# Graph attention and FFN block: fp32 turns and the gather product, one graph at a time, in two row groups of TensorE

### Which function is being tuned?

```python
x (128 graphs, 64 nodes, 384 features):
    y = layernorm(x)
    q, k, v = y @ Wq + bq, y @ Wk + bk, y @ Wv + bv            # 12 heads of 32
    s = q k^T / sqrt(32) + beta * adj, where adj > 0, else -9e15
    x = x + softmax(s) v                                       # within each graph

    normed = layernorm(x) * g1 + b1
    score = sigmoid(normed @ Wr + br)
    chosen = the 10 nodes of the graph with the lowest score
    attn = attention of all nodes of the graph (q2, k2, v2 from normed) @ Wo + bo
    pooled = sum over nodes of score / (sum of score + 1e-6) * normed
    mix = (normed + score * pooled) @ Wm + bm
    h = x + (attn at the chosen nodes, mix at the others)
    n2 = layernorm(h) * g2 + b2
    out = h + gelu(n2 @ W1 + bf1) @ W2 + bf2                   # hidden 1536
```

### What was edited?

The turns of y, of n2 and of the first attention's probabilities, and the gather and pooling product, were one instruction on all 128 rows of a tile. Now each is two instructions, one for each graph of the tile: rows 0 to 63 and rows 64 to 127 of the array, the two graphs' results in two different PSUM banks. A turn then moves 64 columns of the identity, and a gather product 11 columns of Z, whose columns are now ordered graph by graph. The turns of y and n2 go two tiles at a time: four copies read the two banks in half pairs as before in number and size, and each copy waits until both tiles of the pair are turned. Inside the loop a small fp16 product of 128 rows and 2 columns stands before each pair. The turns of nh and of the second attention's probabilities stay as they are.

```diff
--- before.py
+++ after.py
@@ -27,7 +27,8 @@
 TOPK = 10
 SELN = GB * TOPK
 SROWS = HEADS * TOPK
-ZT = 2 * TOPK + 2
+ZG = TOPK + 1
+ZT = 2 * ZG
 YS, YM, YW = SELN, SELN + 3 * GB, 112
 EPS = 1e-5
 MASKED = -9.0e15
@@ -226,11 +227,19 @@
             return psum[HD * i:HD * i + HD, CX_BANK:CX_BANK + KC, 0:GB * HQ * TOPK].rearrange(
                 "p c (b k) -> p c b k", k=HQ * TOPK)[:, :, :, TOPK * i:TOPK * i + TOPK]
 
+        def turned_half(u, o):
+
+            return bank(o[u // 2][u % 2], width=D).rearrange("p (n c q) -> p c n q", n=2, c=KC)
+
+        def half_pair(dst, u):
+            b = u % 2
+            return dst[:, :, u // 2 * 2:u // 2 * 2 + 2, b * NODES:(b + 1) * NODES]
+
         def gathered(buf):
-            return buf[:, :, :].rearrange("p c (t k) -> p c t k", k=2 * TOPK)
+            return buf[:, :, :].rearrange("p c k -> p (c k)").rearrange("p (x b k) -> p b x k", b=2, k=TOPK)
 
         def pooled(buf, i):
-            return buf[:, :, YS + GB * i:YS + GB * (i + 1)].rearrange("p c (t k) -> p c t k", k=2)
+            return buf[:, :, YS + GB * i:YS + GB * (i + 1)].rearrange("p c (t b) -> p b c t", b=2)
 
         def ctx_head(buf, i):
             return buf[HD * i:HD * i + HD, :].rearrange("p (c b q) -> p c b q", c=KC, q=TOPK)
@@ -241,13 +250,17 @@
                  for h in range(2) for i in range(2)] + [resid[:, :, :].rearrange("p t d -> p (t d)")[:, 0:KC * D]]
 
 
-        T1_BANK, V_BANK, K_BANK, Q_BANK = [1, 2, 4, 5], [0, 3, 4, 5], [1, 5, 0], [3, 2, 4]
+        T1_BANKS, V_BANK, K_BANK, Q_BANK = [(1, 2), (4, 5)], [0, 3, 4, 5], [1, 5, 0], [3, 2, 4]
         S_BANK = 2
         PT_BANK, PV_BANK, T2_BANK, V2_BANK, K2_BANK = [0, 2, 0, 2], [4, 5, 4, 5], [4, 0, 1, 5], [3, 2, 4, 5], [0, 1, 3]
         BC_BANK, GP_BANK, YT_BANK, Q2_BANK, PW_BANK, S2_BANK = 2, 4, 5, 1, 0, 2
-        PT2_BANK, CX_BANK, O_BANK, MIX_BANK, SC_BANK, T3_BANK = 4, 0, 3, [3, 4, 5, 0], [0, 3, 1, 2], [0, 3, 2, 4]
-        gp_all = psum[:, GP_BANK, 0:KC * TILES * ZT].rearrange("p (c t k) -> p c t k", t=TILES, k=ZT)
-        gp_gathered, gp_pooled = gp_all[:, :, :, 0:2 * TOPK], gp_all[:, :, :, 2 * TOPK:ZT]
+        PT2_BANK, CX_BANK, O_BANK, MIX_BANK, SC_BANK, T3_BANKS = 4, 0, 3, [3, 4, 5, 0], [0, 3, 1, 2], [(0, 3), (2, 4)]
+        gp_all = psum[:, GP_BANK:GP_BANK + 2, 0:KC * TILES * ZG].rearrange("p b (x k) -> p b x k", k=ZG)
+        gp_gathered = gp_all[:, :, :, 0:TOPK]
+        gp_pooled = gp_all[:, :, :, TOPK].rearrange("p b (c t) -> p b c t", t=TILES)
+        Z_graph = Z[:, :, :].rearrange("p t (b k) -> p t b k", k=ZG)
+        Z_sel, Z_pool = Z_graph[:, :, :, 0:TOPK], Z_graph[:, :, :, TOPK]
+        iota_graph = iota.rearrange("p (b k) -> p b k", k=TOPK)
         PARTS = 6
         PART = HC // PARTS
 
@@ -654,6 +667,11 @@
                 act.wait_ge(ready, count(g, TILES, t + 1))
                 act.copy(dst[0][:, :, t, :], bank(o, width=D).rearrange("p (c n) -> p c n", c=KC)).then_inc(signal, 1)
 
+            def turned_pair(dst, u, o, ready, g, signal):
+
+                act.wait_ge(ready, count(g, TILES, 2 * (u // 2) + 2))
+                act.copy(half_pair(dst[0], u), turned_half(u, o)).then_inc(signal, 1)
+
             def v_high(g, t):
                 act.wait_ge(s["v_ps"], count(g, TILES, t + 1))
                 act.copy(v_stage[:, 0, t, :].rearrange("p (a w) -> p a w", w=VW)[:, :, 0:HD],
...
@@ -799,7 +817,7 @@
                 act.wait_ge(s["mix_ps"], count(g, TILES, TILES))
                 if more:
                     for t in range(TILES):
-                        transposed(space_t_tiles, t, T1_BANK[t], s["t1_ps"], g + 1, s["yT_hi"])
+                        turned_pair(space_t_tiles, t, T1_BANKS, s["t1_ps"], g + 1, s["yT_hi"])
                 for t in range(TILES):
                     act.wait_ge(s["norm3"], count(g, TILES, t + 1))
                     act.activation(n2[:, t, :], hid[:, t, :], ACT.Identity, bias=norm3[4][:, t, 0:1],
@@ -807,7 +825,7 @@
                     if more:
                         v_high(g + 1, t)
                 for t in range(TILES):
-                    transposed(n2T, t, T3_BANK[t], s["t3_ps"], g, s["n2T_hi"])
+                    turned_pair(n2T, t, T3_BANKS, s["t3_ps"], g, s["n2T_hi"])
                 if first:
                     high(2 * KC)
                     act.wait_ge(s["f1_bias_set"], 4)
@@ -921,6 +939,12 @@
                 dve.tensor_tensor(dst[1][:, :, t, :], bank(o, width=D).rearrange("p (c n) -> p c n", c=KC),
                                   dst[0][:, :, t, :], ALU.subtract).then_inc(signal, 1)
 
+            def low_pair(dst, u, o, ready, g, signal):
+
+                dve.wait_ge(ready, count(g, TILES, u + 1))
+                dve.tensor_tensor(half_pair(dst[1], u), turned_half(u, o), half_pair(dst[0], u), ALU.subtract)\
+                   .then_inc(signal, 1)
+
             def y_stats(g, t):
                 dve.wait_ge(s["x_in"], count(g, 16, 16))
                 stats(t, xin[:, t, :], norm1, s["stats1"])
...
@@ -1086,13 +1110,14 @@
                 steps.settle()
                 steps.done(dve.reciprocal(rsum[:, :], ssum_e[:, :]))
                 steps.done(dve.tensor_scalar(unchosen[:, :], rank[:, :], float(TOPK), None, ALU.is_ge))
-                steps.done(dve.tensor_tensor(Z[:, :, 0:2 * TOPK], iota.unsqueeze(1).to_broadcast([P, TILES, 2 * TOPK]),
-                                             rank[:, :].unsqueeze(2).to_broadcast([P, TILES, 2 * TOPK]), ALU.is_equal))
+                steps.done(dve.tensor_tensor(
+                    Z_sel, iota_graph.unsqueeze(1).to_broadcast([P, TILES, 2, TOPK]),
+                    rank[:, :].unsqueeze(2).unsqueeze(3).to_broadcast([P, TILES, 2, TOPK]), ALU.is_equal))
                 steps.settle()
                 steps.done(dve.tensor_tensor(share[:, :], score[:, :], rsum[:, :], ALU.mult))
                 steps.settle()
                 halves = half.unsqueeze(1).to_broadcast([P, TILES, 2])
-                dve.tensor_tensor(Z[:, :, 2 * TOPK:ZT], halves, share[:, :].unsqueeze(2).to_broadcast([P, TILES, 2]),
+                dve.tensor_tensor(Z_pool, halves, share[:, :].unsqueeze(2).to_broadcast([P, TILES, 2]),
                                   ALU.mult).then_inc(s["z_set"], 1)
                 if first:
                     dve.wait_ge(s["k2_bias_set"], 1)
@@ -1129,7 +1154,7 @@
 
                 steps.done(dve.tensor_tensor(score_m[:, :], score[:, :], unchosen[:, :], ALU.mult))
                 steps.done(dve.tensor_tensor(whole_share[:, :], ssum[:, :], rsum[:, :], ALU.mult))
-                dve.tensor_copy(Y_sel, Z[:, :, 0:2 * TOPK])
+                dve.tensor_copy(Y_sel.rearrange("p t (b k) -> p t b k", k=TOPK), Z_sel)
                 dve.tensor_copy(Y_tiles[:, :, YM:YM + 2], unchosen[:, :].unsqueeze(2).to_broadcast([P, TILES, 2]))
                 steps.settle()
                 steps.done(dve.tensor_tensor(score_g[:, :, :], halves,
...
@@ -1241,7 +1266,7 @@
                     v_low(g + 1, 2)
                     v_low(g + 1, 3)
                 for t in range(TILES):
-                    low(n2T, t, T3_BANK[t], s["n2T_hi"], g, s["n2T_lo"])
+                    low_pair(n2T, t, T3_BANKS, s["n2T_hi"], g, s["n2T_lo"])
                 if first:
                     lows(2 * KC)
                 steps.end()
@@ -1332,19 +1357,33 @@
                 if part == PARTS - 1:
                     last.then_inc(s["f2_ps"], 1)
 
+            def turn_pair(src, t, o, ready, g, signal):
+
+                pe.wait_ge(ready, count(g, TILES, t + 2))
+                if not isinstance(g, int):
+                    pe.matmul(psum[:, o[0], 0:2], ident_h[:, :], ident_h[:, 0:2], start=True, stop=True)
+                for n in range(2):
+                    for c in range(KC):
+                        for b in range(2):
+                            own = slice(b * NODES, (b + 1) * NODES)
+                            col = (n * KC + c) * NODES
+                            last = pe.transpose(psum[:, o[b], col:col + NODES], src[own, t + n, c * P:(c + 1) * P],
+                                                ident[own, own])
+                last.then_inc(signal, 2)
+
             def front_turns(g):
 
-                for t in range(TILES):
-                    if t >= 2 and not (isinstance(g, int) and g == 0):
-                        pe.wait_ge(s["mix_read"], count(g - 1, TILES, t))
-                    turn(y, t, T1_BANK[t], s["y_ready"], g, s["t1_ps"])
+                for t in range(0, TILES, 2):
+                    if t == 2 and not (isinstance(g, int) and g == 0):
+                        pe.wait_ge(s["mix_read"], count(g - 1, TILES, 3))
+                    turn_pair(y, t, T1_BANKS[t // 2], s["y_ready"], g, s["t1_ps"])
 
             def front_values(g):
 
                 for t in range(TILES):
                     if t < 2 and not (isinstance(g, int) and g == 0):
                         pe.wait_ge(s["h_ready"], count(g - 1, TILES, t + 1))
```

(39 more changed lines are left out.)

### What does the profiler show before the change?

The page is one execution under the profiler, slowest core; times in us unless marked ns, Lnnn a source line. Parts: engine busy times, 40 slices in busy tenths (PEclk is TensorE's granted clock), DMA queues, the critical chain, the costliest instruction groups (busy, mean ns, idle before and its releaser), DMA issues.

```text
span 1842.6 us, 46129 instructions
## 1 busy us (share of the span) xinstructions
PE 1785.5 (97%) x18257; PEld 1079.8 (59%) x18257; DVE 1110.0 (60%) x3191; ACT 919.6 (50%) x1665; POOL 727.1 (39%) x991
## 2 busy tenths in 40 slices
PE   6789999999999999999999999999999999999989
PEld 3565655656566565655656565565655656565554
DVE  6765664747656574765747556574765747466450
ACT  4546455454554546355454555545455454545533
POOL 2234344434343433443444433443444344434422
PEclk9779999999999999999999999999999999999999
DMA  5210101001010100101001010100101001010000
GB/s 177 69 39 11 39 20 35 20 14 34 16 39 20 34 10 16 39 20 34 24 11 34 16 39 20 34 15 13 36 20 36 23 11 34 16 39 19 15 14 18
DMA packets 70796, 54.03 MB, mean 29 GB/s; under 512 B 47418, under 2 KB 70548, under 8 KB 70548
## 3 DMA queue, kind: packets, MB, share of 16 engines
q1 hardware_dynamic: 70548, 50.60, 9.7%
HBM read 25.01 MB, written 12.58 MB: 20 GB/s over the span
## 4 chain that ended last, share of the span: by engine, by line
PE 86%; DVE 9%; POOL 2%; issue 2%; ACT 0%; DMA 0%; DVEq 0%; POOLq 0%; SPq 0%; ACTq 0%
PE psum L1263 47%; PE psum L1329 16%; PE psum L1555 5%; PE psum L1521 3%; PE psum L1271 2%; PE psum L1428 2%; PE psum L1453 2%; PE psum L1438 2%; PE psum L1544 2%; POOL x L562 2%; PE psum L1597 1%; DVE x L1005 1%; DVE space_u L994 1%; PE psum L1300 1%; DVE scratch L1080 1%
## 5 line engine op out<-in xcount | busy, mean ns | idle before, releaser
L508 POOL TENSOR_TENSOR hT_lo<-space_g,hT_hi 128x512 f16<-128x512 f32 x192 | 222.2, 1157 | 361.1 <-ACT hT_hi L643 361.1
L1263 PE MATMUL psum<-space_n,w_hi 128*128 128x512 f16 x1152 | 344.6, 381 | 1.6 <-DVE space_n L921 1.6
L500 POOL TENSOR_TENSOR rstd<-ve,minus_half 128x1 f32<-128x1 f32 (+1 forms) x192 | 116.8, 608 | 382.4 <-DVE neg_mean L909 380.5
L1329 PE MATMUL psum<-w_hi,hT_lo 128*128 128x384 f16 x768 | 250.8, 327 | 0.0
L1329 PE MATMUL psum<-w_hi,hT_hi 128*128 128x384 f16 x768 | 250.6, 326 | 0.0
L1329 PE MATMUL psum<-w_lo,hT_hi 128*128 128x384 f16 x768 | 250.5, 326 | 0.0
L1263 PE MATMUL psum<-space_n,w_lo 128*128 128x512 f16 x576 | 218.8, 380 | 0.0
L642 ACT ACTIVATE space_g<-psum,vecs 128x512 f32<-128x512 f32 x192 | 132.1, 688 | 170.6 <-PE psum L1263 170.2
L1263 PEld LDWEIGHTS psum<-space_n,w_hi 128*128 128x128 f16 x1152 | 107.4, 98 | 127.8 <-issue 3.7
L994 DVE TENSOR_TENSOR space_u<-psum,space_u 128x768 f16<-128x768 f32 x64 | 60.8, 951 | 157.9 <-ACT space_u L703 157.9
L985 DVE TENSOR_TENSOR space_p<-psum,mask 128x768 f32<-128x768 f32 x64 | 61.3, 958 | 126.0 <-PE psum L1428 126.0
(11 more groups left out here) (247 smaller groups left out, 4094.1 us busy)
## 6 DMA issues: line engine op xcount, KB each, us to landing
vB<-space_v SPq DMA_DIRECT2D x256, 49.5 KB, 2.0
xin<-x_dram SPq DMA_DIRECT2D x16, 768.0 KB, 4.8
out_dram<-resid SPq DMA_DIRECT2D x64, 192.0 KB, 1.9
hT_hi<-L_ffn_W_dram SPq DMA_DIRECT2D x4, 576.0 KB, 4.0
adj_in<-adj_dram SPq DMA_DIRECT2D x16, 128.0 KB, 4.6
hT_lo<-L_ffn_W_dram SPq DMA_DIRECT2D x3, 576.0 KB, 3.9
hT_hi<-L_gnn_Wv_dram SPq DMA_DIRECT2D x1, 576.0 KB, 5.9
hT_hi<-L_gnn_Wk_dram SPq DMA_DIRECT2D x1, 576.0 KB, 7.0
```

The lines of the kernel that those rows point to most:

```text
L500: steps.done(pl.tensor_tensor(rstd[:, t, :], ve[:, t, :], minus_half[:, 0:n], ALU.pow))
L508: pl.tensor_tensor(hT[1][:, m, :], gel[m % 2][:, :], hT[0][:, m, :], ALU.subtract)\
L1263: last = pe.matmul(o, lhs(k, a), rhs(k, b), start=(n == 0), stop=(n == total_ - 1))
L1329: last = pe.matmul(bank(6 + t % 2, width=D), hT[a][:, m, t * P:(t + 1) * P], w_2[b][:, m, :], start=(n == 0), stop=(n == 3 * HC - 1))
```

### How fast was the old version?

| What | Value |
| --- | --- |
| Time, median of 3 runs (lowest, highest) | 1847.3 us (1847.24, 1849.23) |
| Profiled execution: its own time, its span | 1844.54 us, 1842.6 us |
| Mean granted TensorE clock | 0.983 of full |
| TensorE busy, matmuls (weight loads) | 1785.5 us, 97% (1079.8 us, 59%) |
| VectorE, ScalarE, GpSimd busy | 60%, 50%, 39% |
| Chain of waits: TensorE, VectorE, GpSimd, issue | 86%, 9%, 2%, 2% |
| Turns of y, nh and n2 (576 instructions) | 81.2 us busy |
| Turns of the first attention's probabilities (384) | 51.6 us busy |
| Gather and pooling product (384 records) | 47.7 us busy |

### Faster or slower?

The edit cost 0.66% of the run time.

The changed kernel takes 1863.36 us, the median of 5 runs (1849.24 to 1864.61), against 1847.3 us before (5 runs, 1847.03 to 1852.33): a ratio of 1.0066, 95% interval 1.0046 to 1.0087. It is slower, where the forecast of 1827 us had it faster. The profiled execution was the fastest of the five: 1849.24 us, span 1847.3 us, mean granted clock 0.976. The other four had clocks of 0.967 to 0.971 and took 1859.0 to 1864.6 us. Before, the profiled clock was 0.983.

The account below looks back on a forecast made before the run. TensorE's own time was taken to decide (97% busy, 86% of the chain of waits). 1847 less 38 for turns, plus 14 for array division changes, plus 4 for waits, gave 1827 us; 8 times in 10 between 1793 and 1872.

Parts of the forecast that it names:

- the sum: Whole kernel: 1847 us before, less 38 for turns, plus 14 for array division changes, plus 4 for waits, gives 1827 us.
- The two other outcomes that were priced: Two slower cases for weight loads, about 1905 us and near 1860 us; slower had chance 0.34 in all.
- the loads of two row groups: Rival: half-height loads run one after the other, turns gain nothing, gather doubles (43 us more): about 1905 us; no separate chance.
- a turn's load is not as long as the gather's: Rival claimed the opposite: load as long as the gather's, turns stay at 109 ns, near 1860 us; no separate chance.
- A pair of turns at 60 ns: 48 turns in each of 16 groups: row groups side by side, 49 ns less each, 38 us less.
- the changes of the array's division: Some ten more switches of array tiling in a group, small added matmuls included: 0.9 us a group, 14 us in all.
- The gather without gain: Gather products stay bound by weight loads: two half-height loads side by side still cost 113 ns, no gain.
- Waits given back: Copies wait for two tiles, and weigh already starts just as its operand arrives: 4 us given back.

Follow-up runs that it names:

- the repeat: The changed kernel with no edit, timed again beside new runs of the kernel before: 1857.84 us (10 runs), ratio 1.0050.

### Why was the prediction wrong?

**The main cause: the TensorE clock.** The forecast was 1827 us, 20 us less than before; the kernel took 1863.4 us, 16.1 us more, which lies in the stated range of 1793 to 1872 us but on the other side. The step that failed is a term that the sum did not have: TensorE's clock was taken as given. Cutting the gather and pooling product into one product for each graph halved the columns that it moves (11 for 22) and not its time: a group's gather takes 2.78 us against 2.70 us, since the weight loads set its pace (in the same two row groups it takes 2.79 us with 22 columns). Near the end of that stretch or just behind it the granted clock often falls from 2.4 to 1.2 GHz, and the group in which it does is about 1.6 us longer. With the other graph's columns moved as well, everything else kept, the kernel took 1845.4 us; the changed kernel beside it took 1857.8 us. Those 12.5 us (3 to 18 us when the ten runs of each are resampled) are the halved columns, and the two traces have 1 place with a fall against 8. With the old gather and the new turns the kernel took 1842.3 us, 0.2% less than before.

The traces taken together say the same. The three whose gather moves 22 columns (before, new turns with the old gather, all columns moved) have 3, 2 and 1 falls behind gathers from the second group on, each beginning 3.2 to 3.6 us behind the gather's start. The four that move 11 columns and have nothing else inside the gather (the changed kernel twice, the gather changed alone, and the changed kernel with two more products behind the gather) have 6, 8, 6 and 6, beginning anywhere from 1.8 to 4.1 us behind it, and of these seven traces only they have falls of double length.

**Not in the forecast at all.** Neither the sum nor the other outcomes that were priced had a change of the clock in them. The profile of before had the hint, a mean clock of 0.983, and its trace had three falls after the first group, each beginning 0.6 to 0.9 us behind the end of a gather, in groups of 111.1 to 111.2 us against 109.62 us. Whoever asks of a proposed edit "does this stretch move fewer columns in the same time?" would have found the risk. The two other outcomes that were priced did not occur: the loads of two row groups do not run one after the other (that was 1905 us), and a turn's load is not as long as the gather's (1860 us, near the measured time for another reason).

**A pair of turns at 60 ns: right inside a stretch, too low for short stretches.** The forecast took a turn's load to be an estimated 55 ns, and let the two row groups run side by side. In the trace a new pair of turns follows each 62 ns, where one full turn took 109 ns; in stretches of six pairs the two turns of a pair start 3 to 7 ns apart (in the second half of the stretch of twelve 30 to 33 ns, at nearly the same pace). The Trainium skill ("TensorEngine Tiling (Array Packing)", Key Properties) says that different tiles of the array load and multiply in parallel and that a change of the tiling mode drains TensorE; the trace agrees with the first, and for the second it shows a first pair that takes 0.11 us. But the stretches are only 6 or 12 pairs long. Whole stretches come to 86 ns a pair (1.03 us for 12, 0.52 us for 6), and the turns of y and n2, with a small product of 0.10 us ahead of each six pairs, fell only from 1.31 to 1.25 us. All 48 turns of a group gave 0.78 us (0.66 for the probabilities, 0.06 each for y and n2), 12.5 us in all. The forecast had 38 us less 14 us for the changes of the array's division, 24 us. The mis-sized term is those changes and edges: 48 turns at 47 ns less would be 2.26 us in a group, so edges and small products took about 1.5 us of it, and not 0.9 us.

**The gather without gain: right.** It was forecast to stay bound by its loads, and it went from 2.70 to 2.78 us. The 0.08 us do not show in the time: the next products that need its result start 3.83 us behind its start before and 3.84 us after, and with the gather alone changed a group without a fall takes 109.62 us, as before. What was missed is that such a product can move fewer columns without becoming shorter.

**Waits given back: more than forecast.** A group without a fall went from 109.62 to 109.28 us, 0.34 us less, where the turns gave 0.78 us. So 0.44 us came back, 7 us in all against the 4 us forecast. Most of it can be placed. The second weighing of the values by the turned probabilities now waits 0.30 us for VectorE, where it waited 0.12 us. The product that puts the results back into the rows of a group's fourth tile, behind the turns of y, starts 0.29 us behind the product before it, where it was 0.16 us; by the program it needs a copy that now waits for a pair of tiles. And the first of the turned probabilities starts 0.25 us behind the product before it, where it was 0.16 us.

**The account.** At full clock the change is 0.34 us in each of 16 groups, 5.4 us, faster (12.5 us from the turns less 7 us of waits), against 20 us forecast. The measured 16.1 us slower means, as an estimate, that the falls cost about 21 us more than before in the typical execution. Span times mean clock, which leaves the clock out, gives 1803.0 us for the execution at 0.976 and 1800.8 us for one at 0.967 (span 1862.3 us), nearly the same work at another clock, and 1811.3 us before. That is 8 to 10 us less and not 5.4 us, so the estimate of 21 us is good to some 5 us.

**What stays open.** Why both parts together cost more than their sum (+16.1 us, or +11.2 us in the repeat, against 7.9 us for the gather alone and -4.2 us for the turns alone). The places of the falls give a lead. In the changed kernel, with groups of 109.28 us, falls come in groups that follow each other, five in a row in one trace and four in the other. In kernels with groups of 109.6 us they come mostly four or five groups apart, with 11 columns as with 22. So the length of the group seems to matter beside the columns; that is argued from the traces and not shown. Two more products behind the gather, which made a group without a fall 109.61 us long as before, gave 1858.0 us at clocks of 0.972 to 0.976, which does not decide it. And with all columns moved the clock still ranged from 0.973 to 0.982, wider than the 0.981 to 0.985 of before.

### What carries over to other kernels?

Cutting a product into row groups pays for turns, where moving columns set the pace; it pays nothing where weight loads do, and each short stretch has an entry to pay, so put many such pairs side by side. Where TensorE's share is high, look at the granted clock stretch by stretch before cutting columns from a product whose time will not shrink: here removing them saved nothing and cost 12.5 us. Look at the clocks of all timed executions and not only at the profiled one, which here was the fastest of its five.

### What did the runs show of the hardware that was not expected?

- The clock fell behind a stretch in which TensorE had waited only 0.30 us and shows as busy for 2.60 of 2.90 us. The Trainium skill ("TensorE: Matmul & The Clock Gate", HAM oscillation) tells of idle gaps as what brings the clock down. Here the wait was the same 0.3 us before and after, and TensorE was busy for 108.2 of 109.3 us in a group without a fall with 11 columns and with 22; the trace with 11 had falls in 8 places and the one with 22 in one.
- The fp32 load of a turn is shorter than the fp32 load of a product of the same shape: half-height pairs follow at 62 ns for turns and at 112 ns for the gather. The Trainium skill ("TensorE: Matmul & The Clock Gate", LDWEIGHTS) gives one rule by columns, which makes an estimate of 128 / 1.2 = 107 ns; the gather agrees with it, the turns do not.
- Halving the rows does not shorten a load: 199 and 141 ns for 64 rows as for 128. The Trainium skill (the same page and section) says so too, and the trace agrees.
- The changed kernel spread over 1843.7 to 1865.1 us in 10 runs with its clock (0.967 to 0.979): span times clock stays within 1801.4 to 1803.7 us. The kernel before, in 19 runs beside them, stayed within 1842.6 to 1849.8 us.
